# Splitting maxima, exponentials and expert sums into two steps each in a planned decoder pipeline, with new priorities and new split points

## What was changed

The item `scores` of an attention with 16 heads had one turn on DVE, in which the maxima of four banks were taken; it now has two turns with two banks each, and other items may be ordered between them. The item `probs` of 16 heads gets two turns on ACT in the same way. `experts_down` gets two turns on DVE: the first takes the bias and experts 0 to 3, the second takes experts 4 to 7, the last addition and the statistics. `bank_use` follows, so that the plan sees the banks come free by turn. No instruction is added, removed or changed in shape. The durations given for `qkv` of the 16-head attentions on ACT are changed, and so is the sum of those of `experts_down` on DVE (4.8 to 4.0). `URGENCY` is another table, and three of the five entries of `SPLIT` move to a later item of the chain: `lin1` to the fourth cell, `own_out` to the second cell, the `qkv` of SELF1 to `own_out`. With these the orders of all engines and the choice of banks come out anew.

```diff
     residual = ("dve", 0.49, 0.83), ("pool", 0.5, 0.85)
     wide = what is CROSS0 or what is SELF1
     if kind == "qkv":
-        return {0: (("pe", 0, 0.65), ("dve", 0.88, 0.54), ("act", 0.6, 1.3)),
-                1: (("pe", 0, 0.65), ("act", 0.88, 1.8))}.get(what.n, (("pe", 0, 0.65), ("act", 0.88, 1.2)))
+        return {0: (("pe", 0, 0.65), ("dve", 0.88, 0.54), ("act", 0.65, 1.5)),
+                1: (("pe", 0, 0.65), ("act", 0.88, 1.46))}.get(what.n, (("pe", 0, 0.65), ("act", 0.88, 1.2)))
     if kind == "scores":
-        return {0: (("pe", 0, 1.7), ("dve", 2.09, 2.35)), 1: (("pe", 0, 0.8), ("dve", 1.16, 2.48))}.get(
+        return {0: (("pe", 0, 1.7), ("dve", 2.09, 1.2), ("dve", 1.2, 1.2)),
+                1: (("pe", 0, 0.8), ("dve", 1.16, 1.25), ("dve", 1.25, 1.25))}.get(
             what.n, (("pe", 0, 0.42), ("dve", 0.71, 1.37)))
     if kind == "probs":
-        return {0: (("pe", 0, 1.65), ("act", 2.05, 2.42)), 1: (("pe", 0, 1.65), ("act", 2.05, 2.06))}.get(
+        return {0: (("pe", 0, 1.65), ("act", 2.05, 1.22), ("act", 1.22, 1.22)),
+                1: (("pe", 0, 1.65), ("act", 2.05, 1.04), ("act", 1.04, 1.04))}.get(
             what.n, (("pe", 0, 0.85), ("act", 1.17, 1.21)))
     if kind == "pv":
         return {0: (("pe", 0, 0.8), ("act", 1.13, 0.6)), 1: (("pe", 0, 1.6), ("act", 2.0, 0.6))}.get(
...
         "gate": (("pe", 0, 0.1), ("dve", 0.4, 0.64), ("pool", 0.7, 0.36)),
         "gates": (("act", 0, 0.21), ("pool", 0.25, 2.36)),
         "experts_up": (("pe", 0, 1.75), ("act", 1.09, 1.8), ("pool", 1.9, 2.62), ("dve", 2.75, 1.12)),
-        "experts_down": (("pe", 0, 4.0), ("dve", 1.2, 4.8), ("pool", 4.9, 0.86)),
+        "experts_down": (("pe", 0, 4.0), ("dve", 1.2, 1.9), ("dve", 1.9, 2.1), ("pool", 2.1, 0.86)),
         "own_out": (("pe", 0, 0.15), *residual),
         "lin1": (("pe", 0, 0.87), ("act", 1.2, 1.13)),
         "lin2": (("pe", 0, 0.87), ("dve", 1.24, 1.22), ("pool", 0.92, 1.0)),
...
 
 
     if kind == "scores":
-        return [(0.0, 1, (j + 1) / 4) for j in range(4)]
+        return [(0.0, 1 + j // 2, (j % 2 + 1) / 2) if what.heads == 16 else (0.0, 1, (j + 1) / 4) for j in range(4)]
     if kind == "probs":
-        return [(0.1 * j, 1, (j + 1) / 4) for j in range(4)]
+        return [(0.1 * j, 1 + j // 2, (j % 2 + 1) / 2) if what.heads == 16 else (0.1 * j, 1, (j + 1) / 4) for j in range(4)]
     if kind == "qkv" and what is CROSS0:
         return (0.0, 2, 0.8),
     if kind == "conv":
...
         return (0.0, 1, 0.4 if what is SELF1 else 1.0),
     return dict(ssd=((0.0, 1, 0.5), (0.7, 1, 1.0), (1.4, 2, 0.5), (1.4, 2, 1.0)),
                 experts_up=((0.0, 1, 0.65), (0.87, 3, 1.0)),
-                experts_down=((0.0, 1, 0.1), (0.1, 1, 0.5), (2.0, 1, 0.85))).get(kind, ((0.0, 1, 1.0),))
+                experts_down=((0.0, 1, 0.15), (0.1, 1, 1.0), (2.0, 2, 0.8))).get(kind, ((0.0, 1, 1.0),))
 
 
 HOP = 0.2
 PE_ITEM = 0.08
 CONV_AHEAD = 2
 
-URGENCY = dict(ssd_out=-40, causal_p=40, turn_x=40, conv=-20, lin1=-40, pv=5, conv_silu=-10, experts_down=-40)
+URGENCY = dict(ssd_out=-40, causal_p=40, turn_x=20, conv=-20, lin1=20, turn_m=40, pv=5, conv_silu=-10, mask=-20, project=5, dt=-10, scores=20, cum=20)
 
 
 
 ITEMS = list(chain())
 INDEX = {item[:2]: k for k, item in enumerate(ITEMS)}
-SPLIT = [INDEX[at] for at in (("qkv", CELLS[5]), ("lin1", None), ("own_out", None), ("qkv", SELF1), ("gate", None))]
+SPLIT = [INDEX[at] for at in (("qkv", CELLS[5]), ("qkv", CELLS[3]), ("qkv", CELLS[1]), ("own_out", None), ("gate", None))]
 STATS_IN = {("mixer_out", None): "x1", ("project", CROSS0): "x2", ("experts_down", None): "x3",
             ("turn_v", SELF1): "x4", ("own_out", None): "xa", ("project", CROSS1): "xb",
             ("lin2", None): "xc", ("add_x4", None): "x5", ("turn_node", None): "node", ("add_x5", None): "x6"}
...
                     elif kind == "probs":
                         if what is CROSS0:
                             act.wait_ge(mask_ready[s], 2)
-                        for j in range(what.groups):
+                        for j in range(2 * part, 2 * part + 2) if what.heads == 16 else range(what.groups):
                             job = (kind, what.n, s, j)
                             b = arrived(act, job)
                             to = probs(s, what.per_group * j, what.per_group)[0:what.keys]
...
                     link(ins)
                     dve.tensor_tensor(gated, gated, z_silu[:, s, :], ALU.mult).then_inc(gated_ready[s], 1)
 
+                expert_sums = [[] for _ in slots]
                 for kind, what, s, part in body.turns["dve"]:
                     here[0] = (kind, what)
                     if kind in ("qkv", "scores", "turn_v", "project"):
...
                                           bias, ALU.add).then_inc(keys_read[s], 1)
                     elif kind == "scores":
 
-                        for j in range(a.groups):
+                        for j in range(2 * part, 2 * part + 2) if a.heads == 16 else range(a.groups):
                             job = (kind, n, s, j)
                             b = arrived(dve, job)[:, 0:a.per_group * a.keys].rearrange("p (m t) -> p m t", m=a.per_group)
                             read_out(dve.tensor_reduce(tops(s, a, j), b, AX, ALU.max), job)
...
                         read_out(ins, job)
                     elif kind == "experts_down":
 
-                        job = ("down_b", s)
+                        half, added = part, expert_sums[s]
+                        sums = (y[:, s, :], attn_N(s, CROSS0))
+                        if half == 0:
+                            job = ("down_b", s)
+                            b = arrived(dve, job)
+                            take(dve.tensor_tensor(y[:, s, :], b[:, 0:DM], x_N[:, s, :], ALU.add), job)
+                        job = ("down", s, half)
                         b = arrived(dve, job)
-                        take(dve.tensor_tensor(y[:, s, :], b[:, 0:DM], x_N[:, s, :], ALU.add), job)
-                        sums, added = (y[:, s, :], attn_N(s, CROSS0)), []
-                        for half in range(2):
-                            job = ("down", s, half)
-                            b = arrived(dve, job)
-                            for e in range(4):
-                                part, gate_e = b[:, e * DM:(e + 1) * DM], comb[:, s, 0, 4 * half + e:4 * half + e + 1]
-                                to = sums[e % 2]
-                                if (half, e) == (1, 1):
-                                    wait_read(dve, ("down", s, 0))
-                                elif half or e > 1:
-                                    dve.wait_ge(dve_step, added[3 * half + max(e - 2, -1)])
-                                if half == 0 and e == 1:
-                                    ins = dve.tensor_scalar(to, part, gate_e, None, ALU.mult)
-                                else:
-                                    ins = dve.scalar_tensor_tensor(out=to, in0=part, scalar=gate_e, in1=to, op0=ALU.mult,
-                                                                   op1=ALU.add)
-                                if e < 3:
-                                    steps[0] += 1
-                                    ins.then_inc(dve_step, 1)
-                                    added.append(steps[0])
-                            read_out(ins, job)
-                        dve.wait_ge(dve_step, added[5])
-                        wait_read(dve, ("down", s, 1))
-                        link(dve.tensor_tensor(y[:, s, :], y[:, s, :], sums[1], ALU.add))
-                        y_statistics(s)
+                        for e in range(4):
+                            product, gate_e = b[:, e * DM:(e + 1) * DM], comb[:, s, 0, 4 * half + e:4 * half + e + 1]
+                            to = sums[e % 2]
+                            if (half, e) == (1, 1):
+                                wait_read(dve, ("down", s, 0))
+                            elif half or e > 1:
+                                dve.wait_ge(dve_step, added[3 * half + max(e - 2, -1)])
+                            if half == 0 and e == 1:
+                                ins = dve.tensor_scalar(to, product, gate_e, None, ALU.mult)
+                            else:
+                                ins = dve.scalar_tensor_tensor(out=to, in0=product, scalar=gate_e, in1=to, op0=ALU.mult,
+                                                               op1=ALU.add)
+                            if e < 3:
+                                steps[0] += 1
+                                ins.then_inc(dve_step, 1)
+                                added.append(steps[0])
+                        read_out(ins, job)
+                        if half == 1:
+                            dve.wait_ge(dve_step, added[5])
+                            wait_read(dve, job)
+                            link(dve.tensor_tensor(y[:, s, :], y[:, s, :], sums[1], ALU.add))
+                            y_statistics(s)
```

## What the kernel has to compute

```python
def reference(x, ctx, mask, ...):                       # x: (64, 128, 128) f32, ctx: (64, 120, 128) f32
    x = _layernorm(x + _L0_attn_ref(x, ...))            # state-space mixer: projection, conv, silu, scan over 32 heads
    x = _layernorm(x + _L0_xattn_ref(x, ctx, ...))      # cross attention, 16 heads, 120 keys      (CROSS0)
    x = _layernorm(x + _L0_ffn_ref(x, ...))             # 8 experts, top 2, width 256
    x = _layernorm(x + _L1_attn_ref(x, ...))            # self attention, 16 heads, 128 keys       (SELF1)
    x = _layernorm(x + _L1_xattn_ref(x, ctx, ...))      # own part, cross attention of 8 heads (CROSS1), feed forward
    x = _layernorm(x + _L1_ffn_ref(x, ...))             # six attentions of 8 heads in a row       (CELLS)
    return x

# inside the two attentions of 16 heads
attn = jax.nn.softmax(score, axis=-1)                   # a maximum per row and head, then exp
# inside the experts
out = jnp.einsum('eth,te->th', eo, comb)                # sum over 8 experts, weighted by the gate
```

## Baseline

| what | value |
|---|---|
| median of 3 runs | 6644.19 us (6643.26 to 6662.82) |
| the profiled execution: its own time, its span | 6656.81 us, 6654.7 us |
| TensorE (PE) busy | 5819.8 us, 87% |
| VectorE (DVE) busy | 4637.8 us, 70% |
| ScalarE (ACT) busy | 4371.0 us, 66% |
| GpSimd (POOL) busy | 3383.4 us, 51% |
| mean granted TensorE clock | 0.944 of full speed |

### Profiler output for the unedited kernel

The page is one execution under the profiler, slowest core; times in us unless marked ns, Lnnn a source line. Parts: engine busy times, 40 slices in busy tenths (PEclk is TensorE's granted clock), DMA queues, the critical chain, the costliest instruction groups (busy, mean ns, idle before and its releaser), DMA issues. The chain is left out here.

```text
span 6654.7 us, 185893 instructions
## 1 busy us (share of the span) xinstructions
PE 5819.8 (87%) x73187; PEld 4732.7 (71%) x73187; DVE 4637.8 (70%) x15516; ACT 4371.0 (66%) x12737; POOL 3383.4 (51%) x4553
## 2 busy tenths in 40 slices
PE   5888889888888889889888888898898898898887
PEld 4767777777677677677777777777777777777775
DVE  5856866866866866866866866876776776776753
ACT  4656756757756756766766766766766766766754
POOL 3643653654654553554554554564564564464541
PEclk8989999999999999999999999999999999999998
DMA  2000000000000000000000000000000000000000
GB/s 87 2 6 3 4 7 3 4 7 3 4 6 4 4 6 4 4 6 4 4 6 4 4 3 7 4 3 7 4 3 7 4 3 7 4 3 6 4 2 3
DMA packets 57260, 43.36 MB, mean 7 GB/s; under 512 B 30328, under 2 KB 55296, under 8 KB 55680
## 3 DMA queue, kind: packets, MB, share of 16 engines
q1 hardware_dynamic: 56320, 30.76, 1.6%
HBM read 26.55 MB, written 4.19 MB: 5 GB/s over the span
## 5 line engine op out<-in xcount | busy, mean ns | idle before, releaser
L834 PE MATMUL bank<-big 32*128 32x128 f32 (+7 forms) x20006 | 1524.8, 343 | 313.8 <-DVE top_score L1637 93.0
L1557 DVE SCALAR_TENSOR_TENSOR big<-bank,cols,big 128x127 f32<-128x127 f32 (+2 forms) x6144 | 1630.6, 343 | 132.4 <-ACT big L1189 131.2
L834 PEld LDWEIGHTS bank<-big 32*128 32x128 f32 (+3 forms) x20006 | 1003.7, 193 | 619.3 <-issue 285.8
L1388 POOL TENSOR_TENSOR tanh_v<-tanh_v,big 128x512 f32<-128x512 f32 x768 | 976.0, 1271 | 842.8 <-ACT tanh_v L1200 664.0
L1637 DVE TENSOR_REDUCE top_score<-bank 128x2 f32<-128x256 f32 (+3 forms) x2304 | 936.7, 470 | 474.6 <-PE bank L834 473.4
L1389 POOL TENSOR_TENSOR big<-tanh_v,big 128x512 f32<-128x512 f32 x768 | 978.4, 1274 | 60.2
L1189 ACT ACTIVATE big<-bank,cols 128x128 f32<-128x128 f32 x2048 | 767.0, 466 | 284.0 <-PE bank L834 282.8
L1278 ACT ACTIVATE big<-bank 128x256 f32<-128x256 f32 (+2 forms) x2048 | 676.5, 423 | 380.0 <-PE bank L834 379.9
L1347 POOL TENSOR_SCALAR rstd<-mv 128x1 f32<-128x1 f32 x640 | 145.3, 227 | 1456.0 <-DVE mv L1504 1320.1
L834 PE MATMUL bank<-x_in_T,in_w 128*128 128x128 f32 x4608 | 680.7, 293 | 47.2 <-DVE big L1557 14.6
L834 PE MATMUL bank<-big,shape_c 32*128 32x128 f32 (+2 forms) x13312 | 673.0, 284 | 15.2 <-ACT head_values L1261 11.9
(11 more groups left out here) (176 smaller groups left out, 10525.5 us busy)
## 6 DMA issues: line engine op xcount, KB each, us to landing
x_in_T<-in_x_T SPq DMA_DIRECT2D x64, 64.0 KB, 2.9
big<-in_prep SPq DMA_DIRECT2D x1, 4096.0 KB
x_N<-in_x SPq DMA_DIRECT2D x64, 64.0 KB, 1.8
out_x<-y SPq DMA_DIRECT2D x64, 64.0 KB, 1.6
ctx_T<-in_ctx_T SPq DMA_DIRECT2D x64, 60.0 KB, 1.8
in_w<-in_w_in SPq DMA_DIRECT2D x1, 2320.0 KB
up_w<-in_up SPq DMA_DIRECT2D x1, 2048.0 KB
misc_w<-in_misc SPq DMA_DIRECT2D x1, 1412.0 KB
```

The source lines that it names most:

```text
L834: return pe.matmul(o, lhsT, rhs, start=start, stop=stop, skip_group_check=True)
L1388: link(pool.tensor_tensor(th, th, u, ALU.mult))
L1557: ins = dve.scalar_tensor_tensor(out=v[:, t, back:], in0=b[:, t * P:(t + 1) * P - back], scalar=col("taps", TAPS * ch + TAPS - 1 - back), ...
```

## Timing with the edit

The edit cost 1.0% of the run time.

The changed kernel takes 6717.34 us (median, 6712.16 to 6728.56) against 6650.56 us for the kernel before: the ratio is 1.0101, with a 95% interval from 1.0079 to 1.0123. It is slower by 1%, and the forecast was 6600 us. Medians, ratios and intervals leave out the few executions in which the same kernel ran at a far lower granted clock (8284.32 us at 0.617 in one case). Each experiment's ratio is to the kernel before as timed beside it: 6645.61 us for the first four kernels, 6654.23 us for the two near ties.

A forecast was written before the change was run, and what follows sets the result against it. TensorE was taken to bound the kernel, with some 56 us of 500 to win at most. About 35 us from the trips and some 12 us at the end made -47 us, from 6644 to about 6600 us, range 6510 to 6695 us.

The forecast's parts named there:

- TensorE bounds the kernel: Repeated body: TensorE busy 444 of 500 us, so at most some 56 us can be won, only by better order.
- The finer turns and the new plan: Repeated body: finer turns and finer bank releases gain 3 us a trip, over 12 trips about 35 us.
- The saving comes from the waits around the maxima: Attention maxima: VectorE idle 473 us before them; TensorE idle 116 us and weight loads 98 us until one was done.
- The 214 us: TensorE's and its weight loads' waits for maxima, about 16 us in each of 13 trips; a fifth taken as gain.
- The new split points: Work of three slots moves from draining to filling body; a third of 37 us idle at the end, some 12 us.
- The way to the other side: New order makes TensorE wait 4 us more in each of 12 trips: about 6692 us; slower by over 0.3%: chance 0.23.

The follow-up runs named there:

- the first four kernels: Idle time filled with spare matmuls: changed kernel 6654.89 us, kernel before 6621.41 us; changed kernel with old tables 6756.40 us; kernel before with new tables 6994.83 us.
- the two near ties: Changed kernel with one priority altered (causal_p 20 in place of 40), 6698.22 us, or with one added (mixer_out 20), 6687.16 us.

## Review

### Why the prediction was wrong

The changed kernel took 6717.3 us, where 6600 us were forecast and the kernel before took 6650.6 us. The main cause: in the new order TensorE's clock stands at 1.2 GHz in place of 2.4 GHz for 66.3 us of a trip (one pass of the repeated body), in the old one for 49.7 us. This is called low time. In lines through the eleven trips of each kernel a microsecond of it costs 0.34 to 0.44 us, so the 16.7 us more are worth 62 to 80 of the 82 us that the eleven trips grew. With the new order kept and 67 spare matmuls per trip, whose results are overwritten, put into TensorE's idle time, low time fell to 39.0 us and the kernel took 6654.9 us in place of 6717.3 us, although it did more work.

- **TensorE bounds the kernel, and nothing is added or removed.** Right: 73187 matmuls before and after, 87% and 88% busy.
- **The finer turns and the new plan save 3 us of idle time a trip, so 35 us in all.** The first half held and the second failed. Idle time fell by 4.6 us a trip, from 57.0 to 52.4 us. But the forecast took TensorE's busy time as fixed by the instructions, and it rose by 12.1 us a trip, from 449.7 to 461.8 us. This is the step that made the forecast wrong: saved idle time was counted as saved time. The same matmuls took longer where the granted clock was lower, and the new order had more of such time.
- **The saving comes from the waits around the maxima.** Wrong in place. VectorE's wait for scores grew from 473.4 to 508.2 us, and TensorE's for the maxima from 116.2 to 123.6 us. TensorE's idle time shrank elsewhere, for instance before the matmuls of `big`, most of them of 32 rows, from 313.8 to 256.4 us. The 214 us from which the saving was taken also counted time twice: in the trip from 945.21 us of the kernel before, some 6 of the 10 us that weight loads waited for maxima lie inside TensorE's own waits for them. That the 3 us came near the 4.6 us of idle time saved was luck. (The plan itself, as `schedule` works it out, is 474.2 us for the old repeated body and 472.1 us for the new.)
- **The new split points bring 12 us at the two ends, a third of the 37 us idle in the last 155 us.** Right in sign; near in size by luck. The start with the filling grew by 8.7 us, last and drain shrank by 18.6 us, together 9.9 us gained. But the last 155 us have 40 us of idle time now and not less than 37, the 8.7 us stood nowhere in the sum, and the clock took part: low time fell from 108.7 to 59.0 us in the filling and rose from 88.1 to 145.6 us in last and drain. With the new priorities and split points and the coarse turns it was a gain of 24.7 - 15.1 = 9.6 us.
- **The way to the other side: the new order makes TensorE wait 4 us more a trip, 6692 us.** The side was right and the mechanism wrong. TensorE waits less, and at the same granted clock (0.96) a trip takes 505 us in both kernels. The kernel with the new priorities and split points but the old coarse turns did lose in the way described, in part: it had 72.4 us idle a trip, 101.2 us of low time, and took 6994.8 us in all.

What stays open. At the same clock the new order's trip of 505.07 us has 5.3 us less idle time and 5.7 us more busy time than the old order's trip of 504.65 us; over the groups of matmuls this is spread thin (the largest part, for those with `cell_w`, is 2.3 us), and no run tells why. Nor is it known which feature of the new orders raises low time. All four orders with finer turns have 61 to 66 us, with the old priorities and split points (65.2 us) as with the new, and two orders that differ from the changed kernel's in one priority moved it by no more than 5 us. The new priorities and split points with the coarse turns have 101.2 us. So each half of the change raised low time by itself, in the one order tried for each, and no run parts the finer turns from the changed durations.

### What to carry to other kernels

Where TensorE bounds a kernel on one core and an order is planned from fixed durations, idle time saved in the plan isn't yet time saved: read busy time and granted clock per repetition before and after, and compare repetitions with the same clock. A loop that repeats one order does this for nothing, since its copies differ in little but the clock (499.8 and 517.8 us for one order here). Where idle time for an input can't be planned away, spare matmuls into the bank already claimed can pay for themselves: 24 us of 6646 in the kernel before and 62 us of 6717 in the changed one.

### What the runs showed of the hardware

- The clock fell without a long idle gap. Before the fall shown here TensorE was busy for 1.26 of 3.40 us, with products of 32 rows and transposes, and its longest wait was 2.29 us; the following stretch of 6.8 us then ran 96% busy at half clock. A fall comes back within 3 us of the same offset in all eleven trips, but not every fall does: low time in one order ran from 41.0 to 75.1 us a trip.
- A microsecond at 1.2 GHz in place of 2.4 GHz cost 0.29 to 0.58 us of trip time in the lines fitted to the eleven trips of each of eight kernels. The Trainium skill's figure of a half for the penalty (TensorE: Matmul & The Clock Gate, section HAM oscillation — how this bites in real kernels) lies within this.
- Spare matmuls of 512 columns in TensorE's idle time (67 and 62 a trip) raised the mean clock of a whole launch from 0.931 to 0.952, and from 0.944 to 0.957, with idle time of 40.7 and 44.7 us a trip still left.
